# Tile-ordered rows of layers 1 to 3: 16 block gathers and 16 stores in place of 896 single-tile copies

### Which function is being tuned?

```python
edge_index = jnp.stack([src, dst])
h = jnp.maximum(_layernorm(x, axis=-1), 0.0)
x = x + _L0_gnn_ref(h, edge_attr_3, edge_attr_64, ..., edge_index)       # tp = f(w, s[dst], v[dst]); segment_sum(tp, src)
h = jnp.maximum(_layernorm(x, axis=-1), 0.0)
x = x + _L1_gnn_ref(h, node_vec1, src, dst, edge_attr_4, edge_attr_10, ...)   # y = l[src]; segment_sum(m, dst)
h = jnp.maximum(_layernorm(x, axis=-1), 0.0)
x = x + _L2_gnn_ref(h, edge_attr_4, ..., edge_index)                         # segment_sum(m, dst)
h = jnp.maximum(_layernorm(x, axis=-1), 0.0)
x = x + _L3_gnn_ref(h, node_vec1, edge_attr_4, edge_attr_8, ..., src, dst)   # segment_sum(edge_feat, dst)
```

### Which lines change?

The start of every tile is written to a small DRAM tensor and read back as 112 rows of 8, one partition for each group of 8 tiles. Block i takes tile number i // 2 of every group and half of its 128 rows: one indirect gather on GpSimd brings 112 pieces of 64 rows (8 KB) into the buffer `gath`, and one store on SyncE writes them to tile order as 7168 pieces of 128 bytes. The gathers stand in GpSimd's program behind the scatters of chunks 10 to 25, one for each chunk, and the stores in SyncE's program two chunks later. Each gather waits until the store before it has landed, since both use the one buffer. The copies are gone from both queues, and with them ScalarE's waits for the given rows and the tile starts. VectorE gets a wait for the table stores before it clears `sel`, a buffer from which those stores read.

```diff
@@ -34,6 +34,7 @@
 CHUNK = 23
 CHUNKS = COLS // CHUNK
 TCOLS = -(-TILES // P)
+B_WIDTH = 32
 PAIRS = GT // 2
 LAG_SC = 2
 LEAD = 6
@@ -52,12 +53,14 @@
 R2, R3 = math.sqrt(2.0), math.sqrt(3.0)
 assert COLS % CHUNK == 0 and CHUNKS % 2 == 0 and GROUPS % 2 == 0
 SEGMENTS = (0, 8, 18, CHUNKS)
-COPY_FROM = 6
-BEHIND = 2
+BLOCKS_FROM = 10
+BLOCK_LANES = 64
+BLOCK_STEPS = GT * (P // BLOCK_LANES)
 GIVEN_FIRST, GIVEN_EACH = 10, 4
-assert COPY_FROM + BEHIND == SEGMENTS[1] and GIVEN_FIRST + GIVEN_EACH * (SEGMENTS[1] - 2) == CHUNKS
-SPREAD = TCOLS * P // (CHUNKS - COPY_FROM)
-assert SPREAD * (CHUNKS - COPY_FROM) == TCOLS * P and SPREAD % (2 * GT) == 0
+assert BLOCKS_FROM >= SEGMENTS[1] + 2 and BLOCKS_FROM % 2 == 0 and BLOCKS_FROM + BLOCK_STEPS + 2 <= CHUNKS
+assert GIVEN_FIRST + GIVEN_EACH * (SEGMENTS[1] - 2) == CHUNKS
+ROW_GROUPS = TCOLS * P // GT
+assert BLOCK_LANES * B_WIDTH <= 2 * GT * NF
 MARKS, PREFIXES, AHEAD = 8, 4, 4
 BANK = 512
 WORK = 2 * PRODS * 320 + 2 * 1024
@@ -241,6 +244,7 @@
         sorted_dram = nc.dram_tensor("rows_sorted", (P * COLS + P, B_W), F32).ap()
         guide_dram = nc.dram_tensor("tile_guide", (1, RECORDS * RECORD), I32).ap()
         release_dram = nc.dram_tensor("release", (1, 2 * HALVES), I32).ap()
+        starts_dram = nc.dram_tensor("tile_starts", (1, TCOLS * P), I32).ap()
         index_dram = nc.dram_tensor("columns", (P, COLS), I32).ap()
         first_node_dram = nc.dram_tensor("tile_first_node", (TCOLS * P,), F32).ap()
         table_dram = [nc.dram_tensor(f"table_{n}", (NPAD, NF), F32).ap() for n in range(4)]
@@ -339,6 +343,7 @@
         pos_i = [None, carve(COLS).bitcast(I32)]
         unsorted = carve(1).bitcast(I32)
         starts_row = carve(TCOLS * P).bitcast(I32)
+        block_at = carve(GT).bitcast(I32)
         placing = used[0]
         pos_i[0] = carve(COLS).bitcast(I32)
         key_i = [carve(COLS).bitcast(I32) for _ in range(2)]
@@ -423,7 +428,9 @@
         s_given = [sem(f"s_given{q}") for q in range(2)]
         s_empty = sem("s_empty")
         s_scat = [sem(f"s_scat{q}") for q in range(2)]
-        s_copy = [sem("s_copy_sp"), sem("s_copy_act")]
+        s_blocks = sem("s_blocks")
+        s_block = sem("s_block")
+        s_copy = sem("s_copy")
         s_placed = sem("s_placed")
         s_gp = sem("s_gp")
         s_gd = sem("s_gd")
@@ -527,16 +534,9 @@
         skeys = t["skey"].rearrange("p c -> (p c)").rearrange("(c p) -> c p", p=P)
         tiles_b = rows_dram[1].rearrange("(g p t) c -> p g t c", p=P, t=GT)
 
-        def copy_tiles(eng, kind, part, c):
-
-            for v in range(0, SPREAD // 2, GT):
-                u = part * (SPREAD // 2) + v
-                _, start = nc.values_load_multi_w_load_instructions(
-                    starts_row[0:1, bass.ds((c - COPY_FROM) * SPREAD + u, GT)], engines=(kind,),
-                    min_val=0, max_val=P * COLS, skip_runtime_bounds_check_because="clamped to the number of edges")
-                for w in range(GT):
-                    eng.dma_start(tiles_b[:, bass.ds((c - COPY_FROM) * (SPREAD // GT) + u // GT, 1), w, :],
-                                  given_dram[bass.ds(start[w], P), :].unsqueeze(1)).then_inc(s_copy[part], 16)
+        def block_buffer():
+
+            return gath_flat[0:ROW_GROUPS, 0:BLOCK_LANES * B_W]
 
         def pair_record(kind, i):
 
@@ -660,12 +660,19 @@
                 sp.wait_ge(s_given[q], 16 * (CHUNKS // 2))
             sp.wait_ge(s_empty, 16)
 
-            def rows_and_tiles(c, half, q):
-                stage_rows(c, half, q)
-                copy_tiles(sp, SP, 0, c - BEHIND)
-            pairs(sp, SEGMENTS[1], CHUNKS, rows_and_tiles)
-            for c in range(CHUNKS - BEHIND, CHUNKS):
-                copy_tiles(sp, SP, 0, c)
+            sp.dma_start(starts_dram[:, :], starts_row[0:1, :]).then_inc(s_blocks, 16)
+            sp.wait_ge(s_blocks, 16)
+            sp.dma_start(block_at[0:ROW_GROUPS, :], starts_dram.rearrange("a (g t) -> (a g) t", t=GT)).then_inc(s_blocks, 16)
+
+            def store_block(i):
+                t, lane = i // 2, BLOCK_LANES * (i % 2)
+                sp.wait_ge(s_block, 16 * (i + 1))
+                sp.dma_start(tiles_b[lane:lane + BLOCK_LANES, :, t, :].rearrange("l g c -> g l c"),
+                             block_buffer().rearrange("g (l c) -> g l c", c=B_W)).then_inc(s_copy, 16)
+            for c in range(SEGMENTS[1], CHUNKS):
+                stage_rows(c, c // 2, c % 2)
+                if 0 <= c - 2 - BLOCKS_FROM < BLOCK_STEPS:
+                    store_block(c - 2 - BLOCKS_FROM)
             edge_rows(0)
             wait(sp, s_e[0]["fl"], TILES)
             sp.wait_ge(s_written, 16 * WRITTEN)
@@ -771,11 +778,29 @@
                     pool.indirect_dma_start(
                         rows_dram[0][:, :], bass.IndirectOffsetOnAxis(ap=pos_r[q][:, u:u + 1], axis=0),
                         stage[0][q][:, u * A_W:(u + 1) * A_W], None).then_inc(s_scat[q], 16)
-            pipeline(pool, CHUNKS, 2, 0, 0, scatter)
+            def gather_block(i):
+
+                t, lane = i // 2, BLOCK_LANES * (i % 2)
+                if i == 0:
+                    pool.wait_ge(s_blocks, 32)
+                    pool.wait_ge(s_empty, 16)
+                    for q in range(2):
+                        pool.wait_ge(s_given[q], 16 * (CHUNKS // 2))
+                wait(pool, s_copy, 16 * i)
+                pool.indirect_dma_start(block_buffer(), None, given_dram[:, :],
+                                        bass.IndirectOffsetOnAxis(ap=block_at[0:ROW_GROUPS, t:t + 1], axis=0),
+                                        element_offset=lane * B_W).then_inc(s_block, 16)
+            for c in range(2):
+                scatter(c, 0, c)
+            pairs(pool, 2, BLOCKS_FROM, scatter)
+            for c in range(BLOCKS_FROM, CHUNKS):
+                scatter(c, c // 2, c % 2)
+                if c - BLOCKS_FROM < BLOCK_STEPS:
+                    gather_block(c - BLOCKS_FROM)
             for q in range(2):
                 pool.wait_ge(s_scat[q], 16 * CHUNK * (CHUNKS // 2))
 
-                pool.wait_ge(s_copy[q], 16 * TCOLS * P // 2)
+            pool.wait_ge(s_copy, 16 * BLOCK_STEPS)
             pool.wait_ge(s_flag, 1)
             _, (flag,) = nc.values_load_multi_w_load_instructions(
                 unsorted[0:1, 0:1], engines=(POOL,), min_val=0, max_val=P * COLS,
@@ -1035,15 +1060,7 @@
             assert done == CHUNKS
             act.wait_ge(s_pos[0], 2)
 
-            act.wait_ge(s_empty, 16)
-            for q in range(2):
-                act.wait_ge(s_given[q], 16 * (CHUNKS // 2))
-            act.wait_ge(s_starts, 1)
-
-            def fill_and_copy(c, half, q):
-                fill(c, half, q)
-                copy_tiles(act, ACTIVATION, 1, c - BEHIND)
-            pairs(act, SEGMENTS[1], SEGMENTS[2], fill_and_copy)
+            pairs(act, SEGMENTS[1], SEGMENTS[2], fill)
             act.wait_ge(s_pos[0], 3)
 
             act.wait_ge(s_nodes, 32)
@@ -1052,7 +1069,7 @@
             prep_step = prep_first()
 
             def fill_and_prep(c, half, q):
-                fill_and_copy(c, half, q)
+                fill(c, half, q)
                 step, at = (c - PREP_FROM) * 2, (c - PREP_FROM)
                 for v in range(2):
                     if not is_static(c) or step + v < BLOCKS + 2:
@@ -1063,9 +1080,7 @@
             pairs(act, PREP_FROM + 2, last, fill_and_prep)
             for c in range(last, last + 2):
                 fill_and_prep(c, c // 2, c % 2)
-            pairs(act, last + 2, CHUNKS, fill_and_copy)
-            for c in range(CHUNKS - BEHIND, CHUNKS):
-                copy_tiles(act, ACTIVATION, 1, c)
+            pairs(act, last + 2, CHUNKS, fill)
 
             for n in range(4):
                 L, S, C = LAYERS[n], s_e[n], s_c[n]
@@ -1451,6 +1466,8 @@
                 if n != 2:
 
                     for q in range(2):
+                        if n == 0:
+                            wait(dve, s_p[0][f"td{q}"], 16 * ((BLOCKS + 1 - q) // 2))
                         link(dve.memset(sel[q][:, :, 32:128], 0.0))
                 if n:
                     dve.wait_ge(s_nodes_of, 16 * NODE_LOADS)
```

### What does the profiler show before the change?

The page is one execution under the profiler, slowest core; times in us unless marked ns, Lnnn a source line. Parts: engine busy times, 40 slices in busy tenths (PEclk is TensorE's granted clock), DMA queues, the critical chain, the costliest instruction groups (busy, mean ns, idle before and its releaser), DMA issues. The chain is left out here.

```text
span 8239.4 us, 130589 instructions
## 1 busy us (share of the span) xinstructions
PE 4982.6 (60%) x24426; PEld 3777.8 (46%) x24427; DVE 3571.8 (43%) x11476; ACT 3465.4 (42%) x14607; POOL 4016.3 (49%) x4467
## 2 busy tenths in 40 slices
PE   5254611057777777777767777444444666666667
PEld 3132301035555555666666666333333555555556
DVE  5253600045555555544445556222222544545556
ACT  0000000034444444455555555555566655555554
POOL 6535255544455445354444443655555354444444
PEclk7566755578888888878888888555555777878888
DMA  8212122222222222111111111222222111111111
GB/s 275 92 38 52 32 55 56 52 60 60 62 62 63 62 61 63 36 54 49 48 49 49 51 46 38 62 60 59 59 59 59 46 52 49 51 48 48 51 46 39
DMA packets 644390, 484.28 MB, mean 59 GB/s; under 512 B 437925, under 2 KB 552036, under 8 KB 644148
## 3 DMA queue, kind: packets, MB, share of 16 engines
q0 software_dynamic: 181776, 292.84, 13.1%
q1 hardware_dynamic: 380004, 149.20, 7.3%
q10 hardware_dynamic: 82496, 40.92, 1.7%
HBM read 400.40 MB, written 96.88 MB: 60 GB/s over the span
## 5 line engine op out<-in xcount | busy, mean ns | idle before, releaser
L938 POOL DMA_INDIRECT gath<-table,small x2346 | 2230.1, 951 | 2222.5 <-DVE work L1529 1190.1
L1106 ACT ACTIVATE sel<-acc,rows 128x32 f32<-128x32 f32 x10560 | 2335.9, 308 | 652.7 <-issue 293.0
L1512 DVE TENSOR_TENSOR acc<-acc,bank 128x160 f32 (+1 forms) x3520 | 1217.5, 346 | 2187.2 <-issue 865.1
L1933 PE MATMUL bank<-work,sel 128*128 128x160 f32 (+1 forms) x5280 | 1601.5, 389 | 401.5 <-DVE acc L1512 292.4
L1907 PE MATMUL bank<-w,work 64*128 64x224 f32 (+2 forms) x5280 | 1083.3, 420 | 999.4 <-ACT work L1090 646.1
L1933 PEld LDWEIGHTS bank<-work,sel 128*128 128x128 f32 x5280 | 983.1, 219 | 735.0 <-DVE acc L1512 436.7
L1935 PE MATMUL bank<-work,sel 128*128 128x160 f32 x5280 | 1310.1, 334 | 0.0
L900 POOL DMA_INDIRECT gath<-table,rows x880 | 834.5, 948 | 874.5 <-issue 492.9
L1907 PEld LDWEIGHTS bank<-w,work 64*128 64x128 f32 (+1 forms) x5280 | 656.3, 217 | 1312.2 <-issue 878.2
L771 POOL DMA_INDIRECT rows_a<-acc x782 | 752.9, 963 | 830.5 <-ACT acc L1021 599.7
L1935 PEld LDWEIGHTS bank<-work,sel 128*128 128x128 f32 x5280 | 1062.4, 221 | 60.1
(11 more groups left out here) (291 smaller groups left out, 3413.8 us busy)
## 6 DMA issues: line engine op xcount, KB each, us to landing
rows<-rows_b SPq DMA_DIRECT2D x330, 128.0 KB
gath<-table,small POOLq DMA_INDIRECT x2346
rows_a<-acc ACTq DMA_DIRECT2D x1, 30360.0 KB, 102.9
rows<-rows_a SPq DMA_DIRECT2D x110, 256.0 KB
acc<-in_rows_a SPq DMA_DIRECT2D x34, 793.5 KB
gath<-table,rows POOLq DMA_INDIRECT x880
acc<-in_rows_b SPq DMA_DIRECT2D x34, 368.0 KB
rows_a<-acc POOLq DMA_INDIRECT x782
```

The lines of the kernel that those rows point to most:

```text
L938: pool.indirect_dma_start(gath_all[:, u, :], None, table_dram[n][:, :], bass.IndirectOffsetOnAxis(ap=index_r[q][:, u:u + 1], axis=0)).then ...
L1106: i = act.activation(sel[q][:, t, at:at + BIN], hot, ACT.Copy, scale=e[:, k:k + 1])
L1512: dve.tensor_tensor(sums, sums, bank(6 + b, P, 256 * h, 256 * h + L.width), ALU.add).then_inc(S["fl"].sem, 1)
L1933: pe.matmul(out, sel[qv][:, t, 96:224], work[:, a + NF:a + NF + L.width], start=True, stop=False, skip_group_check=True)
```

### How long did it take before?

| | before |
|---|---|
| device time, median of 3 | 8251.54 us (8246.5 to 8252.77) |
| the profiled execution's own time | 8240.92 us |
| span of the profiled execution | 8239.4 us |
| granted TensorE clock, mean | 0.742 |
| GpSimd busy | 4016.3 us (49%) |
| TensorE busy | 4982.6 us (60%) |
| ScalarE busy | 3465.4 us (42%) |
| VectorE busy | 3571.8 us (43%) |
| placing stage, until TensorE's first matmul of layer 0 | 0 to 1692.1 us |

### What did the forecast say?

Copies were taken to bound the placing stage; from a 1015 us statistics floor, 466 us of scatters and 10 us of gathers put layer 0's first load near 1494 us, saving about 194 us less small waits: 8062 us, range 8044 to 8130.

### What happened to the run time?

New time over old: 0.9841, so faster.

| | before | after |
|---|---|---|
| device time, median of 8 | 8248.56 us (8240.23 to 8254.3) | 8118.89 us (8095.79 to 8133.9) |
| ratio to before, 95% interval | | 0.9841 (0.9827 to 0.9855) |
| the profiled execution's own time / its span | 8240.92 / 8239.4 us | 8123.0 / 8121.6 us |
| node statistics, VectorE's reciprocal | 1013.0 us | 1036.5 us |
| first indirect DMA of GpSimd behind them | 1014.98 us | 1038.52 us |

The kernel is 130 us faster (8248.56 - 8118.89). The placing stage ends 134.4 us earlier; the layers behind it are unchanged and took 17 us more in this one profiled execution. Idle time here is the distance between starts less the 1.265 us from one indirect DMA to the next.

The account below looks back on a forecast made before the run.

Parts of the forecast that it names:

- What bounded the stage: Placing stage from about 480 us: issued copies delay ScalarE's fills, leaving GpSimd's scatters idle for 552.5 us.
- The copies' tail: End of placing stage: after the last scatter at 1645.3 us the queues issued copies until 1687.6 us.
- One block to a chunk: Placing stage: a gather at about one scatter's price and its store, about 15 us, fit into one chunk's 29 us.
- the price that was forecast for the eight gathers behind the statistics: Placing stage, after chunks 18 to 33 start: eight gathers at about one scatter's price add 10 us.
- The rival: Copies' pace set by 128-byte pieces: 79 us a store, kernel about 8475 us; chance of slower by over 0.2%: 0.04.
- The change doesn't move that point: Placing stage: first scatter of chunks 18 to 33, behind the node statistics, stays at 1014.98 us, a VectorE floor.
- A few us go back in small waits: Placing stage: small waits take back a few us of the gain of about 194 us.
- 194 us forecast for the stage: End of placing stage: layer 0's first load issued near 1494 us, not 1687.9, so time falls by about 194 us.

### Why was the prediction right in its direction and nearly half again too large in its size?

The prediction was 8062 us, a gain of about 190, all of it in the placing stage, which ends with TensorE's first matmul of layer 0. The kernel gained 130 us, and the time of 8118.9 us lies in the range of 8044 to 8130. The main cause of the gain is that the 896 single-tile copies are gone: SyncE and ScalarE no longer stand behind their issue, GpSimd's scatters no longer wait for what stood behind it, and the stage ends at 1557.7 us instead of 1692.1. The mechanism was right; two terms that the prediction put at nothing and at a few us took 24 and 38 us. The prediction names nothing that would fill the 68 us between its figure and its upper end, so that the time lies inside, 11 us below that end, is in part luck.

**What bounded the stage (right, for a reason it did not see).** The prediction held that from 480 us on GpSimd's scatters waited behind ScalarE's fills and SyncE's loads, which stood in the queues behind issued copies. The runs bear it out: with the copies gone and nothing in their place the stage ended at 1538.0 us, with the blocks at 1557.7 us, with half of the copies at 1616.8 us, and with all at 1692.1 us. The 552.5 us of idle time that the prediction named as this wait were too many: 141.5 us of them lie ahead of the first scatter at 484.2 us, and 123.3 us are the wait for the node statistics. What it did not see is why the copies took so long. In the kernel before a copy was issued every 0.8 us while GpSimd was quiet and mostly every 4 to 6 us while it scattered, so the copies' price was not their own.

**The copies' tail (right).** The queues of SyncE and ScalarE issued copies for 42 us behind the last scatter; that is gone, and layer 0's first load is now issued 1.5 us behind the last indirect DMA.

**One block to a chunk (right).** A block is one gather of 112 pieces of 8 KB and one store of 7168 pieces of 128 bytes. Each gather was said to cost what a scatter costs, and each store about 15 us, well within a chunk's 29 us. The gathers took 0.94 us each, 1.25 us from one start to the next, and no gather waited for a store. Where the scatters of chunks 8 to 17 were left out, gather and store followed each other every 15.1 to 17.4 us, which bears the 15 us out. Leaving out all blocks ended the stage 19.7 us earlier: 10 us are the price that was forecast for the eight gathers behind the statistics, 9 us are the statistics' own delay by the eight ahead of them, which the prediction put at nothing. The rival, 79 us for a store and a kernel of 8475 us, did not come about. Its price was summed wrongly too: the 45 us a chunk contain the 141.5 us ahead of the first scatter; from 484.2 to 1645.3 us, less the 123.3 us, a chunk took 40 us, which makes 70 us for a store.

**"The change doesn't move that point" (wrong, 24 us).** The node statistics, for which the scatters of chunks 18 to 33 wait, were taken for a floor at 1013 us that depends on VectorE alone. They came at 1036.5 us. Ahead of them the edges are ranked, and for each bin of nodes the ranking needs three matmuls of TensorE as well as a copy of VectorE. TensorE's matmuls end late, or are told of late, while GpSimd issues indirect DMAs in an unbroken run: in the changed kernel 49 bins were ranked in the 306 us of the run and 243 in the 246 us after it. Without the scatters of chunks 8 to 17 the statistics came at 743.3 us. By removing the breaks between chunks, the change removed the time in which the ranking ran. That it depends on the breaks and not on the work was shown by putting pauses of 16 us back into the changed kernel: GpSimd was done with chunks 8 to 17 129 us later, and yet the statistics came at 947.7 us and the kernel took 0.9721 of the time before, where the change stands at 0.9841.

**"A few us go back in small waits" (undersized, 38 us).** Behind the statistics 376 indirect DMAs, scatters and eight gathers, were to follow each other at 1.265 us. They did, but for three breaks, of 38 us together. ScalarE's steps for the table of layer 0 wait for TensorE too, took up to 26 us each where they take 3 alone, and stood ahead of the fills that the scatters need. In the kernel before 22 of the 25 steps fell into GpSimd's breaks, with waits for TensorE of at most 2.3 us. With the steps moved behind all fills of the changed kernel GpSimd was never idle there.

The sum closes: 194 us forecast for the stage, less 24 and 38, is 132 us; 134.4 were measured. The evidence for the first miss stood in the trace of before, in the ranking's bins: 7 in 28 us of scatters, 9 in the 13 us of a break.

### What carries over to other kernels?

A removed wait is worth less when the idle time that it made was somebody else's working time: before a gap of one engine is closed, count what the others get done inside it and outside it, by windows. Here TensorE got the ranking's matmuls and the table's steps done in GpSimd's breaks, and with the breaks closed 62 of 194 us were not gained. A wait that is put down to one engine can also hang on another that works for it, as the statistics did on TensorE. And a duration read from a row is a price under the conditions of that row: one issue of a copy cost 0.8 us or over 5 us, so that with half of the copies only 75 of the 134 us were gained.

### What did the runs show of the hardware?

- Long runs of indirect DMAs from GpSimd, one each 1.265 us, hold up TensorE's matmuls or the signals of their ends: a bin of the ranking (three matmuls and a copy) went from about 0.8 to 8 us. The first 7 us or so of a run are free, 3 to 5 where copies are issued beside it; pauses of 16 us restore that. Behind a run of 300 us the hold-up lasted on for over 20 us, without the blocks too (from 781 to 804 us), behind one of 28 us for 3 to 6 us. Clears on GpSimd don't do it. Bytes don't matter (4 or 276 a row: 49 bins in 306 us either way), nor does it follow the share of time in which the DMA engines are busy: bins took 0.85 us at a share of 0.80, with scatters left out and blocks moved.
- Plain DMAs issued by SyncE and ScalarE are held up at the same times, mostly 4 to 6 us from one issue to the next instead of 0.8, and in the kernel before they got free in the same microsecond as TensorE (645.5 us, 5 us behind the last scatter of a run).
- An indirect DMA took GpSimd 0.96 us for 128 rows of 276 bytes and 0.94 us for 112 rows of 8 KB.
- VectorE's and ScalarE's own instructions were hardly longer: the ranking's copy took 567 ns beside the scatters and 570 ns without them, its compare 337 and 301 ns, ScalarE's copies of TensorE's results for the table 0.28 to 0.30 us throughout. The Trainium skill (SBUF — State Buffer, Who interferes with whom) has VectorE and GpSimd share a pair of SBUF ports and says "PE and ACT never wait on anyone". That is said of ports, and no run here shows TensorE waiting at one; what the traces show is that its completions came late (a matmul begun at 623.86 us was signalled at 630.64 us). What TensorE or its signals wait for, and which part is shared with the indirect DMAs, stays open.
